# Mixture-of-experts attention block on eight cores: one input transfer, the silu weighting on VectorE alone, and position matmuls of tiles 24 to 39 over 264 keys with two-range content matmuls

**Profiler page.** One profiled execution on the slowest core, in us unless ns is written; L12 is line 12 of the kernel. 1 busy time (PEld: TensorE's weight loads), 2 busy tenths in 40 slices (PEclk: granted clock), 3 DMA queues, 4 the chain that ended last, 5 costly groups with the idle time before them and its releaser, 6 DMA issues.

```text
span 164.7 us, 4492 instructions; the slowest of 8 cores (161.7 to 164.7 us)
## 1 busy us (share of the span) xinstructions
PE 148.6 (90%) x1704; PEld 111.9 (68%) x1704; DVE 112.8 (69%) x297; ACT 107.6 (65%) x271; POOL 85.3 (52%) x116
## 2 busy tenths in 40 slices
PE   4699898999999999999995999899999779999980
PEld 3677366676567676677673776677978559989970
DVE  2559989688646786577777779646885996455443
ACT  2337599787665868467794899904679655676620
POOL 5279359699992739700993000103661634575521
PEclk9999999999999999999999999999999999999999
DMA  3101132005579100058000000000000000001001
GB/s 73 26 6 50 56 96 68 6 0 167 128 148 241 28 4 0 4 119 157 0 0 4 0 0 6 0 4 4 0 2 4 0 0 0 0 6 32 0 0 32
DMA packets 7086, 6.05 MB, mean 37 GB/s; under 512 B 787, under 2 KB 6426, under 8 KB 7066
## 3 DMA queue, kind: packets, MB, share of 16 engines
q1 hardware_dynamic: 6400, 5.51, 13.7%
q10 hardware_dynamic: 666, 0.27, 0.8%
HBM read 5.01 MB, written 0.77 MB: 35 GB/s over the span
## 4 chain that ended last, share of the span: by engine, by line
PE 44%; POOL 18%; DMA 10%; DVE 10%; issue 7%; ACT 6%; SPq 2%; ACTq 1%; POOLq 1%; DVEq 0%
POOL w_lo L518 6%; PE T L1068 6%; PE O L1227 6%; DMA w<-in_L_ffn_w 5%; PE S L1200 4%; POOL w_hi L516 3%; PE S L1191 3%; PE S L1272 3%; PE S L1274 3%; PE S L1273 3%; POOL qc L485 2%; PE O L1302 2%; POOL qp L495 2%; PE T L1302 2%; DMA rel_sb<-in_L_attn_rel_table 2%
## 5 line engine op out<-in xcount | busy, mean ns | idle before, releaser
L719 DVE TENSOR_REDUCE neg_max<-S 128x1 f32<-128x512 f32 x64 | 41.1, 684 | 16.9 <-PE S L1200 16.6
L980 ACT ACTIVATE probs<-S,neg_max 128x512 f32<-128x512 f32 x64 | 43.5, 691 | 5.0 <-DVE neg_max L719 4.8
L562 POOL TENSOR_TENSOR act<-act,probsT 128x256 f32<-128x256 f32 x32 | 23.1, 728 | 24.8 <-ACT probsT L1028 24.7
L1068 PE MATMUL T<-ident,probs 128*128 128x128 f32 x256 | 33.4, 273 | 0.9 <-ACT probsT L988 0.9
L988 ACT ACTIVATE probsT<-T 128x512 f32<-128x512 f32 x37 | 21.8, 604 | 16.3 <-PE T L1068 16.3
L1068 PEld LDWEIGHTS T<-ident,probs 128*128 128x128 f32 x256 | 28.9, 141 | 2.3 <-ACT probs L980 0.9
L836 DVE SCALAR_TENSOR_TENSOR h_sb<-S,late_cols,act 128x256 f32<-128x256 f32 x30 | 14.3, 481 | 13.1 <-POOL act L562 11.9
L1191 PE MATMUL S<-k_stack,qc 96*32 96x512 f16 x256 | 20.2, 382 | 0.8 <-ACT probs L980 0.6
L1018 ACT ACTIVATE act<-S,late_cols 128x256 f32<-128x256 f32 x30 | 14.3, 477 | 9.0 <-PE S L1274 8.9
L1227 PE MATMUL O<-probsT,v_pad 128*32 128x128 f32 x512 | 19.8, 278 | 0.2 <-ACT v_pad L1045 0.2
L1200 PE MATMUL S<-toep,qp 128*128 128x136 f16 (+31 forms) x128 | 19.8, 277 | 0.0
(11 more groups left out here) (203 smaller groups left out, 236.4 us busy)
## 6 DMA issues: line engine op xcount, KB each, us to landing
toep<-embedding_lines_dram SPq DMA_DIRECT2D x2, 192.0 KB
k_stack<-splits_dram SPq DMA_DIRECT2D x3, 128.0 KB, 2.7
q_stack<-splits_dram SPq DMA_DIRECT2D x3, 96.0 KB, 2.3
splits_dram<-h_sb SPq DMA_DIRECT2D x1, 256.0 KB, 2.0
out_dram<-xn SPq DMA_DIRECT2D x2, 128.0 KB, 1.9
splits_dram<-act SPq DMA_DIRECT2D x1, 192.0 KB, 2.3
x_in<-in_L_attn_x ACTq DMA_DIRECT2D x2, 64.0 KB, 3.1
x_in<-in_L_attn_x SPq DMA_DIRECT2D x2, 64.0 KB, 2.9
```

What stands on the lines that cost most here:

```text
L562: pool.tensor_tensor(out=act1[:, a, :], in0=act1[:, a, :], in1=c_sb[:, n % NA13, :], op=ALU.mult).then_inc(s_g, 1)
L719: V.tensor_reduce(neg_max[:, t:t + 1], S[t % NS][:, :], AX, ALU.max, negate=True).then_inc(s_m, 1)
L980: A.activation(probs[:, t % NE, :], S[t % NS][:, :], ACT.Exp, bias=neg_max[:, t:t + 1], accum_out=sums[:, t:t + 1]).then_inc(s_e, 1)
L1068: last = pe.transpose(bank[:, t * P:(t + 1) * P], src[:, t, :], ident[:, :])
```

**Starting point.**

| | us |
|---|---|
| median of 3 runs | 167.83 (167.27 to 171.09) |
| profiled execution, its time | 166.43 |
| its span on the slowest core | 164.7 (cores: 161.7 to 164.7) |

**Computes.**

```python
h = layernorm(x)                                   # 512 tokens x 128, per core
Q, K, V = (h @ W.T + b, split in 16 heads of 8)
scores = (Q @ K.T + Q . rel_table[clip(i - j + 127, 0, 254)]) / sqrt(8)
x = x + layernorm(softmax(scores) @ V @ Wo.T + bo)
xf = layernorm(x)
p = softmax(xf @ gw + gb)                          # 32 experts in 8 groups of 4
keep the 4 groups with the largest sum of their two best; of those the 4 best experts; w = their p
y = sum_e w_e * ((silu(xf @ w1_e + b1_e) * (xf @ w3_e + b3_e)) @ w2_e + b2_e)
z = (silu(xf @ sw1 + sb1) * (xf @ sw3 + sb3)) @ sw2 + sb2
out = x + layernorm(y + z)
```

**Patch.**

- x comes by one transfer on SyncE's queue; before it came by four, two of them ahead of the embeddings on ScalarE's queue.
- SyncE stores the second embedding line after the q_stack transfers are issued, not ahead of them. GpSimd's first content queries wait for VectorE's to end. The filler matmuls before the second early position go from 7 to 5.
- GpSimd issues `rstd(1)` and `rstd(2)` of the first half between pieces of the second weight split, not behind it.
- Tiles 24 to 39 take both sides of their position window (264 keys), and their content matmuls are cut in two key ranges, one on `k_stack` LEFT and one on RIGHT. Transposed tiles 57 and 61 go to VectorE.
- The copy of the spread weights (ScalarE) and the multiplication (GpSimd) become one `scalar_tensor_tensor` on VectorE that reads PSUM; VectorE waits for it before it makes `h_sb`. TensorE's `expert_weights` of a block waits for the multiplication two blocks back. ScalarE takes one of the two copies in `weightsT`.

```diff
@@ -53,6 +53,7 @@
 CHUNK = 4
+BOTH = (24, 40)
 REL_STEP = 3
@@ -76,9 +77,9 @@
 EARLY = 1
-ALSO_ACT = (47, 49, 57, 59, 61)
+ALSO_ACT = (47, 49, 59)
 PIECES = 6
-WARM = (3, 5, 1, 1, 2, 7)
+WARM = (3, 5, 1, 1, 2, 5)
 NA13 = 4
@@ -96,8 +97,16 @@
-    half = t >= TILES // 2
-    return (t * QT - MAXLEN if half else 0), (SEQ if half else t * QT + QT + MAXLEN)
+    left, right = t * QT - MAXLEN, t * QT + QT + MAXLEN
+    return (left if t >= BOTH[0] else 0), (right if t < BOTH[1] else SEQ)
+
+
+def key_parts(t):
+
+    left, right = window(t)
+    if t < TILES // 2:
+        return ((LEFT, 0, left), (RIGHT, left, SEQ)) if left else ((RIGHT, 0, SEQ),)
+    return ((LEFT, 0, right), (RIGHT, right, SEQ)) if right < SEQ else ((LEFT, 0, SEQ),)
@@ -202,9 +211,6 @@
-        c_sb = probsT[:, 0, 0:NA13 * HN // P, :].rearrange("p (a t) n -> p a (t n)", a=NA13)
-
-
         scratch = probsT[:, 1, :, :].rearrange("p a b -> p (a b)")
@@ -224,7 +230,7 @@
-        s_x = [sem(f"x_loaded{t}") for t in range(NT)]
+        s_x = sem("x_loaded")
         s_wqk = sem("query_key_weights_loaded")
@@ -309,12 +315,12 @@
         s_cwt = sem("gate_weightsT_ready")
+        s_cwb = sem("gate_weightsT_for_biases")
         s_w13 = sem("expert_weights_split")
...
         s_silu = sem("silu_ready")
-        s_cc = sem("expert_weights_moved")
         s_g = sem("silu_weighted")
@@ -355,8 +361,7 @@
         def _(sp):
-            for t in (0, 1):
-                sp.dma_start(x_in[:, t, :], x_v[:, t, :]).then_inc(s_x[t], 16)
+            sp.dma_start(x_in[:, :, :], x_v).then_inc(s_x, 16)
             for n, v in enumerate((bq, bk)):
@@ -388,9 +393,9 @@
             load_toeplitz(0, RIGHT, s_toep)
-            store_line(1, LEFT)
             sp.wait_ge(s_ql, 2)
             stack(0, q_stack, q_split, (0, 0, 1), slice(P, SEQ), s_qrest)
+            store_line(1, LEFT)
             load_toeplitz(1, LEFT, s_toepl)
@@ -508,16 +513,17 @@
-            def split_weights(n, loaded):
+            def split_weights(n, loaded, pieces):
                 pool.wait_ge(loaded, 32)
-                for piece in range(PIECES):
+                for piece in pieces:
                     at = slice(piece * NB // PIECES, (piece + 1) * NB // PIECES)
...
                                               op=ALU.subtract)
-                last.then_inc(s_w13, 1)
+                if piece == PIECES - 1:
+                    last.then_inc(s_w13, 1)
@@ -531,7 +537,7 @@
-            pool.wait_ge(s_qst, 1)
+            pool.wait_ge(s_qc0, 1)
             content_queries(slice(CHUNK, 2 * CHUNK))
@@ -552,29 +558,17 @@
             reciprocals_by_query(0)
-            split_weights(0, s_w1)
-            split_weights(1, s_w3)
-            def weighted_silu(m):
-
-                n, a = spread_blocks(m), buffer(m)
-                pool.wait_ge(s_silu, m + 1)
-                pool.wait_ge(s_cc, n)
-                pool.tensor_tensor(out=act1[:, a, :], in0=act1[:, a, :], in1=c_sb[:, n % NA13, :],
-                                   op=ALU.mult).then_inc(s_g, 1)
-
+            split_weights(0, s_w1, range(PIECES))
+            split_weights(1, s_w3, range(2))
             rstd(1, blocks(0), 1)
+            split_weights(1, s_w3, range(2, 4))
             rstd(2, blocks(0), 1)
+            split_weights(1, s_w3, range(4, PIECES))
             reciprocals_by_query(1)
-            for m in range(HALVES * NB):
-                if block_of(m)[1]:
-                    weighted_silu(m)
-                if m == BY["rstd1"]:
-                    rstd(1, blocks(1), 2)
-                if m == BY["rstd2"]:
-                    rstd(2, blocks(1), 2)
-                if m == BY["rstd3"]:
-                    rstd(3, blocks(0), 1)
-            rstd(3, blocks(1), 2)
+            for n in (1, 2):
+                rstd(n, blocks(1), 2)
+            for n in range(HALVES):
+                rstd(3, blocks(n), n + 1)
@@ -595,12 +589,10 @@
-            def statistics(n, src, at, loaded=None):
+            def statistics(n, src, at):
...
                 for t in range(nt):
-                    if loaded:
-                        dve.wait_ge(loaded[t], 16)
                     last = V.bn_stats(six[:, at.start + t, :], src[:, t, :])
@@ -643,7 +635,8 @@
             core = slice(LINE_CORE, LINE_CORE + REL)
-            for _ in statistics(0, x_in[:, :, :], everything, s_x):
+            dve.wait_ge(s_x, 16)
+            for _ in statistics(0, x_in[:, :, :], everything):
                 pass
@@ -820,16 +813,18 @@
                 dve.wait_ge(s_cwp, n + 1)
-                V.tensor_copy(cwT_hl[0:CW_HI, half(n)], CW[n][0:CW_HI, 0:HN])
-                V.tensor_copy(cwT[CW_HI:CW_ROWS, half(n)], CW[n][CW_HI:CW_ROWS, 0:HN]).then_inc(s_cwt, 1)
+                V.tensor_copy(cwT_hl[0:CW_HI, half(n)], CW[n][0:CW_HI, 0:HN]).then_inc(s_cwt, 1)
...
                 k, a, last = block_of(m)[1], buffer(m), last_in(m)
+                dve.wait_ge(s_silu, m + 1)
                 if k:
-                    dve.wait_ge(s_g, spread_blocks(m))
-                else:
-                    dve.wait_ge(s_silu, m + 1)
+                    n = spread_blocks(m)
+                    dve.wait_ge(s_c, n)
+                    V.scalar_tensor_tensor(act1[:, a, :], C[n % 2][:, 0:HN], 1.0 / CW_SCALE, act1[:, a, :], ALU.mult,
+                                           ALU.mult).then_inc(s_g, 1)
+                    dve.wait_ge(s_g, n)
                 if last is not None:
@@ -910,8 +905,6 @@
             A = nc.scalar
-            for t in (2, 3):
-                act.dma_start(x_in[:, t, :], x_v[:, t, :]).then_inc(s_x[t], 16)
             act.dma_start(rel_sb[0:REL_ROWS, :, :], rel.rearrange("(p k) d -> p k d", k=REL_STEP)).then_inc(s_rel, 16)
@@ -1009,6 +1002,11 @@
+            def weightsT(n):
+
+                act.wait_ge(s_cwp, n + 1)
+                A.activation(cwT[CW_HI:CW_ROWS, half(n)], CW[n][CW_HI:CW_ROWS, 0:HN], ACT.Copy).then_inc(s_cwb, 1)
+
             def silu(m):
@@ -1016,16 +1014,6 @@
                 A.activation(act1[:, a, :], A13[a][:, 0:HN], ACT.Silu, bias=bias).then_inc(s_silu, 1)
-
-            def take_weights(m):
-
-                n = spread_blocks(m)
-                act.wait_ge(s_c, n)
-                if n == 1:
-                    act.wait_ge(s_pv, NT - 1)
-                if n > NA13:
-                    act.wait_ge(s_g, n - NA13)
-                A.activation(c_sb[:, n % NA13, :], C[spread_blocks(m) % 2][:, 0:HN], ACT.Copy, scale=1.0 / CW_SCALE).then_inc(s_cc, 1)
@@ -1052,8 +1040,10 @@
                 silu(m)
-                if block_of(m)[1]:
-                    take_weights(m)
+                if m == 0:
+                    weightsT(0)
+                if m == BY["weightsT"]:
+                    weightsT(1)
                 if m == BY["normedT_out"]:
@@ -1182,14 +1172,16 @@
                     pe.wait_ge(s_qp, t // PER + 1)
+                if t == BOTH[0]:
+                    pe.wait_ge(s_kleft, 16 * PARTS)
                 if t == TILES // 2:
                     pe.wait_ge(s_toepl, 16)
-                    pe.wait_ge(s_kleft, 16 * PARTS)
                 if t >= NS:
                     pe.wait_ge(s_e, t - NS + 1)
-                for c in range(COLG):
-                    M(S[t % NS][c * ROWS:(c + 1) * ROWS, :], qc[:, c, t, :, :].rearrange("p h i -> p (h i)"),
-                      k_stack[:, c, side_of(t), :], start=True, stop=False)
+                for side, left, right in key_parts(t):
+                    for c in range(COLG):
+                        M(S[t % NS][c * ROWS:(c + 1) * ROWS, left:right], qc[:, c, t, :, :].rearrange("p h i -> p (h i)"),
+                          k_stack[:, c, side, left:right], start=left == 0, stop=False)
@@ -1281,8 +1273,9 @@
                     pe.wait_ge(s_cwt, n + 1)
+                    pe.wait_ge(s_cwb, n + 1)
                 if spread_blocks(m) > 2:
-                    pe.wait_ge(s_cc, spread_blocks(m) - 2)
+                    pe.wait_ge(s_g, spread_blocks(m) - 2)
                 M(C[spread_blocks(m) % 2][:, 0:HN], bc_sel[:, 2 * k - 2:2 * k, :].rearrange("p e f -> p (e f)"),
@@ -1293,7 +1286,6 @@
                 if first:
-                    pe.wait_ge(s_cwt, n + 1)
                     for t in range(HT):
```

**Forecast.** TensorE was taken to pace most attention tiles and steady expert blocks, single chains the rest. From 167.8 us: start -1.3, earlier rstd -0.8, experts +1.0, shorter last block -0.4, giving 166.3 us, range 163.2 to 169.3.

**Outcome.** The edit saved 4.5% of the run time.

| | before | after |
|---|---|---|
| median of 6 runs, us | 167.98 (167.27 to 171.09) | 160.44 (159.92 to 161.07) |
| profiled execution, its time | 166.43 | 161.07 |
| its spans, eight cores | 161.7 to 164.7 | 157.4 to 159.3 |

The ratio is 0.9545, 95% interval [0.9488, 0.9602]: 4.5% faster, and outside the predicted range. The medians differ by 7.5 us, the two profiled executions by 5.4 us only; where the other 2 us are is the question of most of the experiments. Some executions are slower by some per cent, with one die at a lower clock: the medians in us count them, the ratios and the counts of cores leave them out.

What follows compares the result with a forecast made beforehand.

Steps and rivals of the forecast that it cites:

- Two waits of TensorE: Start and attention: TensorE idles 0.61 us for GpSimd's content queries; the earlier rstd is worth up to 0.8 us.
- The start: Kernel start: the store order, with the embeddings first on ScalarE's queue, takes 1.3 us off; input may land later.
- Tiles 24 to 39: Attention tiles: narrower position matmuls save about 1.2 us, extra content matmuls give back some 1.2 us; net zero.
- The 1.2 us saved by narrower position matmuls: Tiles 24 to 39: position matmuls go from 356 keys on average to 264, saving about 1.2 us over eight pairs.
- 30 ns for each narrow content matmul: Tiles 24 to 39: narrow matmuls stay at about 30 ns each, so a small piece costs 0.12 us, not 0.03 to 0.05.
- The experts: Expert stage: net 1 us slower from the weighting on VectorE, with 0.4 us returned by the shorter last block.
- VectorE has room in the steady blocks: Steady expert blocks: of 1.21 us VectorE idles 0.73, so a multiplication of about 0.45 us fits.
- 7 us of added work: Second half's gate and norms, 114 to 137 us: 17 blocks' multiplications add 7 us to a full VectorE.
- 4 us of idle time: Same stretch, 114 to 137 us: VectorE has some 4 us of idle time against the added work.
- 2 to 3 us of freed operations: Same stretch: silent GpSimd should end VectorE's stretched small operations, worth 2 to 3 us.
- The strongest other side: Rival: stretching is not GpSimd's doing, VectorE bounds the first expert half, TensorE stalls 4 us: 169.8 us; no separate chance given.

**Why the prediction was wrong.**

The prediction was 166.3 us in a range of 163.2 to 169.3; measured were 160.44 us, against 167.98 before. It had a term for each main part of the change but summed them to 1.5 us of gain where 7.5 came. No single cause makes the outcome. Four gains of similar size do: about 2.2 us from two orders of work (a store on SyncE's queue and small powers on GpSimd) that had let TensorE wait, 2.0 us from the input transfers, 1.7 us from the weighting among the experts, 1.0 us from the narrower tiles. The step that failed by most is the experts': predicted net 0.6 us slower, measured 1.7 us faster, 2.3 of the 6 us by which the sum was off. The input transfers were undersized by some 1.3 us, the tiles by 1.0, the two orders by about 0.8.

**Two waits of TensorE that can also cost it its clock (predicted about 1.4 us of gain, measured about 2.2).** In the kernel before, TensorE runs dry twice: at about 28 us, until the q_stack transfers have passed SyncE's queue behind two stores and GpSimd has made the content queries, and at about 90 us, until the first half's norm is done, which needs two small powers that GpSimd computes only after splitting the weights. The prediction counted the idle time on the slowest core of one profiled execution (0.6 us and up to 0.8). What it had at nothing is the granted clock. The kernel's time is that of its slowest core. Of 128 core spans of the kernel before, 34 had a mean clock of 0.990 or less; these took 166.0 us in the mean and the others 163.5, and in 13 of the 16 executions the slowest core was one of them. With both orders put into the kernel before, and nothing else, 3 of 32 cores were so low and the time fell to 0.9867 of what it was, by 2.2 us (0.7 to 3.7); the slowest core fell by 2.0 us and the middle one of the eight by 0.9.

How a wait and a fallen clock go together is seen in three kernels. With GpSimd's powers moved alone in the kernel before, waits of 1.45 to 2.02 us for the content queries were followed by a clock of 0.50 for over 3 us on three cores. With the weight split ahead of the powers again in the changed kernel, waits of 2.07 to 3.08 us were followed by it on seven of eight cores, and the kernel took 165.34 us, 4.9 more. With the store ahead again it took 162.30 us, 1.9 more. The profiled execution of the kernel before shows no fallen clock during the work on any core, after a wait of 2.08 us either; that its other executions lost their clock at these two waits is inferred from the means, and moving the powers alone brought 1.3 us with an interval that includes none. The store order was not tried alone in the kernel before. In the changed kernel the powers' order matters more, since the tiles come earlier than before while the w3 weights still have to land: it would have eaten most of what the other parts gain. These prices of 4.9 and 1.9 us therefore do not add up to the 7.5 us with the others.

**The start (predicted 1.3 us together with the 0.6 of the store order, so 0.7; measured 2.0 us for the transfers alone).** That the embeddings stand first on ScalarE's queue was seen, its size was missed. The matmuls on them started at 5.42 us after 2.17 us of waiting for that transfer, and at 3.37 us in the changed kernel: 0.9 us earlier by the queue and 1.1 us by a faster landing. All of it reached the end: with four x transfers again the kernel took 162.46 us.

**Tiles 24 to 39 (predicted no net gain; 1.2 us on six of eight cores, 1.0 in the median with the old windows back).** The 1.2 us saved by narrower position matmuls were read rightly. The step that failed took 30 ns for each narrow content matmul from a group of value matmuls, 64 in 1.89 us, and added them to the time of the wide ones: a pair of tiles would have gone from 0.43 to about 0.59 us. It takes 0.44 us, sixteen content matmuls where there were eight. What hides the narrow ones was not tested.

**The experts (predicted 0.6 us slower; measured 1.9 us less on the traces and 1.7 in the median).** That VectorE has room in the steady blocks was right (0.40 us idle a block remain). For the stretch with the second half's norm and gate the forecast had 7 us of added work against 4 us of idle time and 2 to 3 us of freed operations. The first was near: 16 routed blocks at 0.41 us are 6.6 us. The freed time was larger. Summed over the six groups that shrank (VectorE's pairs at 1.43, 1.39, 1.12 and 0.92 us, and single ones at 0.65 and 0.63), 6.14 us became 2.35, 3.8 us less; a copy of 0.42 us went to ScalarE too, and the hop over ScalarE's copy and GpSimd with its 0.73 us left the way of every block. From the first expert output to the second half's it took 24.84 us and not 26.17. In that stretch VectorE was busy 22.03 us where it had been busy 20.05, so 2.0 more and not the 4 to 5 of the prediction, and its idle time fell from 6.1 to 2.8 us. With ScalarE and GpSimd weighting again it took 26.15 us. With GpSimd merely kept busy beside the blocks, and VectorE's instructions unchanged, it took 26.96 us, VectorE was busy 24.53 us of them, and the kernel took 163.33: contention, not only the shorter way. The Trainium skill ("GPSIMD Engine Reference", section "8. Key points") says that GpSimd shares its SBUF interfaces with VectorE and contends with instructions that have two SBUF inputs or run in a two-port mode; the traces agree, as operations on SBUF alone stretched (a pair of 0.36 us to 0.71) and those with a PSUM operand kept 0.48 us.

**The strongest other side** was that the stretched operations are not GpSimd's doing, so that VectorE becomes the bound and the kernel slower, 169.8 us. It did not come: the operations shortened when GpSimd fell silent.

The parts, each measured by undoing it alone or, for the two orders, by adding them to the kernel before, are 2.2, 2.0 (transfers), 1.0 (tiles) and 1.7 us (weighting), together 6.9 of 7.5. The agreement is within what the interval of the first allows, and not more. The last tiles of attention took 0.4 us more than before (24.67 against 24.28 us from tile 56 to the first expert output); tiles 57 and 61 moved to VectorE there, but that was not tried alone. The later first content queries and the fewer filler matmuls were not tried alone either.

**What to carry to other kernels.**

Price a wait of TensorE twice: as idle time, and as the half clock that can follow it (over 3 us of it, or 10, in these traces; on some cores and not on others with the same wait). Look at it on every core and in the granted clock, since a kernel on eight cores takes the time of the worst one and a single profile may show a mild execution. Keep small operations that a norm needs out from behind long work on an in-order engine, and stores that nobody awaits out from ahead of transfers that somebody does. Before moving work between VectorE and GpSimd, compare the same small VectorE operation with GpSimd busy and silent: that difference belongs in the sum.

**What the runs showed of the hardware.**

- A wait of 3.08 us, with TensorE busy 0.42 of 3.5 us, was followed by a granted clock of 0.50 for about 10 us. After waits of 2.08 us in the same execution, with TensorE busy 1.42 of 3.5 us, the clock of one core fell to 0.51 and that of another stayed at 1.00; in the kernel before, a core with the same wait stayed at 1.00. Waits of 2.02 and 1.54 us elsewhere were followed by 0.50 as well, and two cores fell in their first tiles, after no single wait over 0.8 us.
- Two fp32 operations of eight columns on SBUF took 0.36 us with GpSimd silent, 0.71 us beside three of its multiplications and 1.39 us beside four in the kernel before; operations that read PSUM did not change.
- Content matmuls of 512 fp16 columns in four column groups, cut in ranges of 104 and 408 or 112 and 400 columns, took the same 0.55 us for a pair of tiles from the first to the position matmuls.
- The 8 KB transfer of the embeddings was waited for until 5.42 us when it was issued at 1.73 us behind two of 64 KB, and had landed by 3.37 us when issued first at 0.82 us.
